# Demodulation sums by wide products and ScalarE square roots, contiguous skip products, scan steps released one by one, and a new order of work

**Profiler page.** One profiled execution on the slowest core, in us unless ns is written; L12 is line 12 of the kernel. 1 busy time (PEld: TensorE's weight loads), 2 busy tenths in 40 slices (PEclk: granted clock), 3 DMA queues, 4 the chain that ended last, 5 costly groups with the idle time before them and its releaser, 6 DMA issues.

```text
span 309.8 us, 5717 instructions; the slowest of 8 cores (306.4 to 309.8 us)
## 1 busy us (share of the span) xinstructions
PE 256.0 (83%) x1937; PEld 161.2 (52%) x1937; DVE 189.6 (61%) x353; ACT 124.6 (40%) x329; POOL 151.6 (49%) x167
## 2 busy tenths in 40 slices
PE   8998999400498579759999999899899999998894
PEld 3785885200043105415335476477555848896663
DVE  1665564200668566766768688677788866375763
ACT  1589996500467012012333141212253433344760
POOL 3167989999686454054052461646633213106212
PEclk9999995955556756975999999999999999999999
DMA  5991000000000000000000000000000001000001
GB/s 113 202 303 24 3 1 0 2 0 0 0 1 0 1 0 2 0 2 0 1 0 3 0 2 1 0 3 2 0 1 2 2 0 36 0 3 19 17 20 53
DMA packets 8396, 6.36 MB, mean 21 GB/s; under 512 B 5024, under 2 KB 7200, under 8 KB 8240
## 3 DMA queue, kind: packets, MB, share of 16 engines
q1 hardware_dynamic: 8368, 6.00, 7.5%
HBM read 4.95 MB, written 1.05 MB: 19 GB/s over the span
## 4 chain that ended last, share of the span: by engine, by line
PE 45%; DVE 22%; issue 17%; POOL 7%; ACT 5%; DVEq 1%; POOLq 0%; ACTq 0%
DVE g L1122 18%; PE ps_u L492 13%; PE ps L619 4%; PE ps L637 3%; PE ps_y L501 2%; PE ps L628 2%; PE ps L501 2%; PE ps L527 2%; PE ps_y L553 2%; PE ps L575 2%; PE ps L601 2%; ACT vbd L820 2%; PE ps L591 1%; ACT taps L721 1%; PE ps L471 1%
## 5 line engine op out<-in xcount | busy, mean ns | idle before, releaser
L1122 DVE CUSTOM_DVE_ANT_0 g<-ps_u,g,hi 128x512 f32<-128x512 f32 x126 | 102.0, 809 | 49.4 <-PE ps_u L492 34.4
L492 PE MATMUL ps_u<-xn,Wb 32*128 32x512 f32 x256 | 45.2, 778 | 40.2 <-DVE g L1122 39.7
L492 PEld LDWEIGHTS ps_u<-xn,Wb 32*128 32x128 f32 x256 | 12.4, 217 | 54.5 <-issue 54.1
L721 ACT ACTIVATE taps<-xr,cols 128x128 f32<-128x128 f32 x88 | 27.7, 391 | 20.8 <-POOL taps L283 20.3
L501 PE MATMUL ps<-g,cms 128*32 128x512 f32 x192 | 28.6, 683 | 0.4 <-DVE g L1122 0.4
L888 POOL TENSOR_TENSOR dmr<-dm,half_pow 128x160 f32<-128x160 f32 x1 | 25.9, 25852 | 0.0
L1073 DVE SCALAR_TENSOR_TENSOR nbA<-mvA,rsA 128x1 f32<-128x1 f32 x8 | 5.3, 665 | 23.8 <-POOL rsA L896 23.8
L277 POOL TENSOR_TENSOR xn<-z,rows 128x512 f32<-128x512 f32 x7 | 8.9, 1273 | 18.7 <-PE ps_u L492 18.7
L338 POOL TENSOR_TENSOR room<-room,x_all 128x256 f32<-128x256 f32 x7 | 6.0, 854 | 19.1 <-DVE room L1184 19.1
L331 POOL TENSOR_TENSOR x_all<-x_all,fu 128x256 f32<-128x256 f32 x8 | 5.8, 727 | 18.5 <-DVE fu L1175 18.5
L321 POOL TENSOR_TENSOR room<-qk_all,head_scale 128x512 f32<-128x512 f32 x12 | 12.5, 1058 | 4.7 <-PE ps L575 3.7
(11 more groups left out here) (214 smaller groups left out, 557.2 us busy)
## 6 DMA issues: line engine op xcount, KB each, us to landing
L1T<-L1T_dram SPq DMA_DIRECT2D x1, 1280.0 KB, 11.6
WinT<-WinT_dram SPq DMA_DIRECT2D x2, 512.0 KB, 7.0
out_dram<-room SPq DMA_DIRECT2D x8, 128.0 KB, 2.2
WoutT<-WoutT_dram SPq DMA_DIRECT2D x1, 512.0 KB, 12.2
x_all<-xT_dram SPq DMA_DIRECT2D x2, 256.0 KB, 11.3
x_all<-xT_dram SPq DMA_DIRECT2D x4, 64.0 KB, 3.7
rows<-ln_g_dram SPq DMA_DIRECT2D x1, 256.0 KB, 7.3
rows<-ln_b_dram SPq DMA_DIRECT2D x1, 256.0 KB, 8.5
```

Source lines behind the costliest of these rows:

```text
L492: mm = pe.matmul(ps_u[r][:, :], Wb[32 * r:32 * r + 32, n % 2, i, :], xn[32 * r:32 * r + 32, n % 2, :], start=True, stop=True)
L721: ins = act.activation(by_time(dst), split_time(xr[:, m, t0:t0 + T, :].rearrange("p t s -> p (t s)")), ACT.Identity, bias=col["conv_b"][:, ...
L1122: dve._custom_dve(bass.dve_ops.TENSOR_ADD_SAT, out=g[:, t % RING, :], in0=ps_u[t % UB][:, :], in1=before, s0=hi[:, at], s1=lo[:, at]).then ...
```

**Old kernel.**

| | us |
|---|---|
| median of 2 runs | 313.27 (312.16 to 314.39) |
| the profiled execution | 312.01 |
| span of its slowest core (core 5) | 309.8 |
| spans of the eight cores | 306.4 to 309.8 |
| busy in that span: PE, DVE, POOL, ACT | 256.0, 189.6, 151.6, 124.6 |
| TensorE's mean granted clock, by core | 0.884 to 0.928 of full speed |

**Reference program.**

```python
# layer 0: a state-space block
xr, gate = split(x @ W_in.T, 2);  xr = xr + cond[:, None, :]
xc = silu(causal_conv(xr, 4 taps) + b_conv)
xn = layernorm(xc) * ln_g + ln_b                     # 512 wide
Bm, Cm, dt = split(xn @ W_xproj.T, 3)                # 16 states
dt = tanh(dt @ W_dt.T + b_dt) * 0.01;  Ad = 1 - dt * tanh(A_log)
Bd = Bm * min(norm(xn), 1)
h = clip(h * Ad + Bd * xn, -10, 10);  y = C . h      # one step after another, 64 of them
x = x + ((y + D * xn) * silu(gate)) @ W_out.T
# layer 1: attention with modulated weights, 16 heads of 16
s1, s2 = cond[:, :256], cond[:, 256:]
z = normalise(x * s1)
dc(W, s) = rsqrt(W**2 @ s**2 + 1e-8)                 # five of them: q, k, v with s1, w, u with s2
q, k = (z @ Wq.T) * dc_q, (z @ Wk.T) * dc_k
v = (z @ Wv.T) * dc_v * s2
x = x + (softmax(q k / 4) v) @ Ww.T * dc_w + (v @ Wu.T) * dc_u
```

**Patch.**

1. `sum_squares` makes ten products instead of 20. The squared condition is now the stationary operand (16 columns padded with zeros to 32) and 256 columns of squared weights move. The weights q, k, v and w each have their own 32 output partitions; u follows on the first 32. The result comes out with sequences on partitions, so ACT copies it (two copies) and a new PE call `turn_sums` transposes it (four transposes).
2. POOL's `root_sums` is gone. ACT's `roots` copies the sums with their 1e-8 (two copies) and takes `Sqrt` of 128x160; DVE's `demodulate` begins with a reciprocal and four more instructions on 128x160, a Newton step, each waiting for the one before.
3. `project_u` reads `v_all` as it lies, sequence by sequence, where it read it time by time (a step of 64 values); `demodulate_skip` does the reordering when it reads the bank.
4. Each of the four matmuls of a spread increments the semaphore `u`, and `scan(n, t)` waits for its own one. The other users of `u` count in matmuls.
5. All four lists and the table of banks are new. `project_gate(4)` to `(7)`, `style(0)` and what hangs on it, and `project_u(0)` come earlier in the scan; on PE `project_in(6)`, `(7)` and `transpose_xc(2)` come behind the first spread. `sum_squares` moves from ahead of spread (0, 1) to ahead of spread (1, 0), with `turn_sums` ahead of (1, 2); `roots` stands on ACT between `decay(2)` and `bounds(2)`, `demodulate` on DVE between steps (1, 11) and (1, 12). The lead-in's `keep_busy` has 10 instead of 9 products, and three calls with 2, 10 and 1 are new behind `project_qk(7)`.

```diff
             def sum_squares():
                 pe.wait_ge(s["w_sq"], 2)
                 ps = claim("dsum", 0)
                 for w in range(5):
-                    for c in range(KC):
-                        for k in range(KC):
-                            mm = pe.matmul(ps[:, (w * KC + c) * SEQ:(w * KC + c + 1) * SEQ],
-                                           sq_l1[:, w, k, c * P:(c + 1) * P], sq_cond[:, (0 if w < 3 else KC) + k, :],
-                                           start=(k == 0), stop=(k == KC - 1))
+                    rows_of, half = slice(w % 4 * 32, w % 4 * 32 + 32), slice(w // 4 * DM, (w // 4 + 1) * DM)
+                    for k in range(KC):
+                        mm = pe.matmul(ps[rows_of, half], sq_cond[:, (0 if w < 3 else KC) + k, :], sq_l1[:, w, k, :],
+                                       start=(k == 0), stop=(k == KC - 1))
                 mm.then_inc(s["w_dsum"], 1)
+            def turn_sums():
+                pe.wait_ge(s["w_sums"], 1)
+                ps = claim("dsumt", 0)
+                for c in range(KC):
+                    pe.transpose(ps[:, c * P:(c + 1) * P], sums[:, c * P:(c + 1) * P], ident)
+                for c in range(KC):
+                    mm = pe.transpose(ps[:, DM + c * 32:DM + (c + 1) * 32], sums[0:32, DM + c * P:DM + (c + 1) * P],
+                                      ident[0:32, 0:32])
+                mm.then_inc(s["w_dsumt"], 1)
...
                 for r in range(UB):
-                    mm = pe.matmul(ps_u[r][:, :], Wb[32 * r:32 * r + 32, n % 2, i, :], xn[32 * r:32 * r + 32, n % 2, :],
-                                   start=True, stop=True)
-                mm.then_inc(s["u"], 1)
+                    pe.matmul(ps_u[r][:, :], Wb[32 * r:32 * r + 32, n % 2, i, :], xn[32 * r:32 * r + 32, n % 2, :],
+                              start=True, stop=True).then_inc(s["u"], 1)
...
                         mm = pe.matmul(ps[:, c * P:(c + 1) * P], L1T[:, 4, k, c * P:(c + 1) * P],
-                                       v_all[:, k, seqs(n), times(n)].rearrange("p b t -> p t b"), start=(k == 0), stop=(k == KC - 1))
+                                       v_all[:, k, seqs(n), times(n)], start=(k == 0), stop=(k == KC - 1))
...
             def take_sums():
                 act.wait_ge(s["w_dsum"], 1)
+                ps = product("dsum", 0)
+                act.activation(sums[:, 0:DM], ps[:, 0:DM], ACT.Copy)
+                act.activation(sums[0:32, DM:2 * DM], ps[0:32, DM:2 * DM], ACT.Copy).then_inc(s["w_sums"], 1)
+            def roots():
+                act.wait_ge(s["w_dsumt"], 1)
...
+                act.wait_ge(s["w_dsume"], 1)
                 flat = "p w c b -> p (w c b)"
+                act.activation(dmr[:, :, :, :].rearrange(flat), dm[:, :, :, :].rearrange(flat), ACT.Sqrt)\
+                    .then_inc(s["w_root"], 1)
...
-            def root_sums():
-                pool.wait_ge(s["w_dsume"], 1)
-                flat = "p w c b -> p (w c b)"
-                pool.tensor_tensor(dmr[:, :, :, :].rearrange(flat), dm[:, :, :, :].rearrange(flat),
-                                   half_pow[:, 0:1].to_broadcast([P, 5 * KC * SEQ]), ALU.pow).then_inc(s["w_root"], 1)
...
             def demodulate():
                 dve.wait_ge(s["w_root"], 1)
+                dve.reciprocal(root, root).then_inc(s["w_newton"], 1)
+                dve.wait_ge(s["w_newton"], 1)
+                dve.tensor_tensor(t, root, root, ALU.mult).then_inc(s["w_newton"], 1)
...
+                dve.tensor_tensor(root, root, t, ALU.mult).then_inc(s["w_newton"], 1)
+                dve.wait_ge(s["w_newton"], 5)
...
             def scan(n, t):
-                dve.wait_ge(s["u"], BURSTS * n + t // UB + 1)
+                dve.wait_ge(s["u"], step + 1)
...
             def demodulate_skip(n):
-                    product("skip", n)[:, 0:DM].rearrange("p (c t b) -> p c t b", c=KC, b=SPC),
+                    product("skip", n)[:, 0:DM].rearrange("p (c b t) -> p c t b", c=KC, b=SPC),
```

More of the change, by code:

```diff
@@ L658, in _ @@
-            weights(7); transpose_z(3); read_out(6, 0); project_qk(3); spread(6, 2); transpose_yg(5)
-            transpose_xm(4); project_v(3); project_out(5); spread(6, 3); transpose_v(0); transpose_v(1)
-            read_out(6, 1); read_out(6, 2); scores(0); spread(7, 0); transpose_z(4); project_u(3); project_qk(4)
-            transpose_p(0, 1); spread(7, 1); project_v(4); transpose_p(0, 0); transpose_xm(5); read_out(6, 3)
-            read_out(7, 0); scores(1); transpose_yg(6); spread(7, 2); transpose_z(5); weigh_v(0); project_qk(5)
@@ L663, in _ @@
-            transpose_o(0); project_v(5); transpose_p(1, 0); project_out(6); spread(7, 3); transpose_v(2)
-            transpose_v(3); transpose_xm(6); read_out(7, 1); transpose_p(1, 1); read_out(7, 2); weigh_v(1)
-            read_out(7, 3); transpose_o(1); project_w(0); scores(2); project_w(1); transpose_yg(7); transpose_z(6)
-            project_u(4); project_out(7); project_qk(6); transpose_xm(7); project_u(5); transpose_p(2, 1)
-            project_v(6); transpose_p(2, 0); transpose_z(7); scores(3); project_qk(7); weigh_v(2); transpose_p(3, 1)
@@ new lines, in _ @@
+            transpose_yg(1); spread(2, 2); weights(3); project_out(1); transpose_z(0); read_out(2, 1); spread(2, 3)
+            read_out(2, 2); project_v(0); project_qk(0); spread(3, 0); project_u(0); turn_bc(4); transpose_xc(6)
+            read_out(2, 3); transpose_xm(1); spread(3, 1); read_out(3, 0); project_gate(7); transpose_yg(2)
+            spread(3, 2); project_out(2); read_out(3, 1); weights(4); spread(3, 3); transpose_z(1); transpose_xm(2)
+            read_out(3, 2); project_qk(1); transpose_xc(7); spread(4, 0); project_v(1); transpose_z(2)
@@ new lines, in _ @@
+            read_out(3, 3); project_v(2); project_bc(5); spread(4, 1); project_bc(6); project_bc(7); turn_bc(5)
+            transpose_yg(3); read_out(4, 0); spread(4, 2); read_out(4, 1); project_out(3); spread(4, 3); weights(5)
+            read_out(4, 2); transpose_xm(3); project_u(1); spread(5, 0); project_u(2); transpose_z(3)
+            read_out(4, 3); spread(5, 1); read_out(5, 0); turn_bc(6); project_qk(2); transpose_yg(4); spread(5, 2)
+            read_out(5, 1); project_qk(3); project_v(3); spread(5, 3); weights(6); read_out(5, 2); scores(0)
@@ new lines, in _ @@
+            scores(1); project_out(6); spread(7, 1); read_out(7, 0); transpose_p(1, 1); transpose_xm(6)
+            transpose_p(1, 0); weigh_v(1); spread(7, 2); transpose_o(1); read_out(7, 1); transpose_z(6)
+            project_w(0); project_qk(6); scores(2); spread(7, 3); read_out(7, 2); transpose_p(2, 0); project_w(1)
+            project_v(6); project_u(3); project_u(4); read_out(7, 3); transpose_p(2, 1); project_u(5); scores(3)
+            transpose_yg(7); weigh_v(2); project_out(7); transpose_p(3, 1); transpose_p(3, 0); transpose_xm(7)
@@ new lines, in _ @@
+            project_u(6); weigh_v(3); transpose_o(2); transpose_z(7); project_w(2); project_qk(7); transpose_o(3)
+            project_v(7); project_w(3); keep_busy(2, 2); scores(4); keep_busy(3, 10); scores(5); transpose_p(4, 1)
+            transpose_p(4, 0); transpose_v(4); project_u(7); weigh_v(4); transpose_p(5, 1); transpose_p(5, 0)
+            transpose_o(4); scores(6); project_w(4); transpose_v(5); transpose_v(6); weigh_v(5); transpose_p(6, 1)
+            scores(7); transpose_o(5); transpose_p(6, 0); project_w(5); transpose_v(7); transpose_p(7, 1)
@@ new lines, in _ @@
+            root_front(7); widen_bc(5); gate(pool, 3); spread_c(5); scale_rows(5); lay_b(5); style(pool, 3)
+            shift(pool, 6); norm(6); root_style(3); gain(pool, 7); widen_bc(6); add_skip_product(pool, 1)
+            add_skip_product(pool, 2); skip(pool, 6); gate(pool, 4); spread_c(6); scale_rows(6); lay_b(6)
+            block_keys(pool, 0); block_keys(pool, 1); block_keys(pool, 2); style(pool, 4); gate(pool, 5)
+            shift(pool, 7); skip(pool, 7); norm(7); root_style(4); widen_bc(7); style(pool, 5); scale_rows(7)
```

273 lines of the change are left out of this document (137 added, 136 removed), and 20 rows, old and new, of the table BANKS.

**Outcome.** Run time went down by 11.2%.

The changed kernel takes **278.12 us** (median of 11 runs, 276.13 to 285.33), the kernel before, on the same chip, 313.14 (10 runs, 312.16 to 317.27). The ratio is 0.888, 95% interval 0.885 to 0.890: 35 us less. The forecast was 274 with a range of 262 to 291, so the time lies in the range and 4 us above the forecast.

What follows compares the result with a forecast made beforehand. A 22 us wait for POOL's power bounded the early scan, then the loop of steps and spread, then PE's own work. 309.8 - 22.0 - 1.6 - 7 - 1.5 - 7 + 2 - 1 = 271.7, plus 2.2 outside: 274 us, range 262 to 291.

Steps and rivals of the forecast that it cites:

- Gap, -22.0: Scan between steps (0, 8) and (0, 9): the power leaves POOL and the idle gap of 22.0 us goes.
- What replaces it: ACT's copies and square root, DVE's five instructions at 1.5 us; 0.3 to 1 us remain, counted in the scan's term.
- Sums, -1.6: Second spread: the sums of squares no longer hold it back, 2.56 us less 0.95 counted under the clock.
- clock, -7: Early tiles' spreads run at 2.4 instead of 1.2 GHz: 7 us less, ends -9 and 0.
- Increments, -1.5: Spreads: one increment per matmul lets the first step start earlier, 0.05 us in each of 32 bursts.
- The rival, 284: Increments follow one after another and the first comes no earlier, so each burst loses 0.26 us; chance 0.07.
- the sum of 278: Forecast total if each further increment costs 26.3 ns, 2.5 us more over 32 bursts instead of a gain.
- Tail, -7: Behind the scan: shorter skip products and work moved ahead, less busy-keeping products, give 7 us; ends -12.3 and -3.3.
- Lead-in, -1: Ahead of the first spread: fewer ACT instructions and two fewer PE projections give 1 us, between -3 and +2.
- The scan's five terms: Gap -22.0, sums -1.6, clock -7, increments -1.5, and +2 for work moved into the scan, Newton's step included.
- the clock stays low in the early tiles: Rival: early tiles' bursts gain PE work, but much is transposes and 16-column products; the 7 us not gained, 281; chance 0.15.

Runs made afterwards that it cites:

- The kernel with only the roots: Kernel before, with only the power moved from POOL to ACT's square root and DVE's Newton step; old lists, sums, skip products and increments: 296.72 us.
- the two kernels in pieces: Changed kernel with DVE's demodulation instructions spread over four pauses between bursts, 278.19 us; the same without Newton's four other instructions, 277.96 us.
- the residual later: Changed kernel with DVE's demodulation in pieces and residual(0) moved from behind step (1, 12) to behind (1, 15): 283.04 us.
- the fill in tiles 4 and 5: Changed kernel with nine more busy-keeping products on PE, three each in bursts (4, 2), (4, 3) and (5, 0): 277.96 us.

**Why the prediction was right, and where not.**

- **Gap, -22.0: right.** 22.0 by the rows, 22.0 in burst (1, 2) when the power was put back. The 22.9 of that run's time hold some 2.7 us of low clock behind the gap as well.
- **What replaces it: the step that was mis-sized.** I took 1.5 us for DVE's five instructions, 0.9 to 2.1. Under `demodulate` they take 1.14 + 0.33 + 0.33 + 0.24 + 1.27 = 3.3, the whole block 4.9, and burst (1, 2) is 3.3 longer than 5.22, not 0.3 to 1. I had scaled by width alone, which missed two things. A reciprocal is not a product: it takes 1.14 us by itself where a product of that width takes 0.33, so even with POOL idle the five take 2.4. And I left out what POOL does at the time. The Trainium skill ("SBUF — State Buffer", "SBUF: two separate sides") says that a VectorE instruction with two inputs in SBUF and a GpSimd instruction that reads SBUF lock each other out for a whole instruction. The rows agree: 0.33 us alone, 1.27 beside a POOL instruction of 1.27. The kernel with only the roots shows the same, three products at 1.24, 1.34 and 1.28. That the block costs less than it looks is shown by the two kernels in pieces. Of the two table loads each is 1.28 us, with ACT's next instruction right behind it (71.27), so the 5.3 us for the two that the forecast gave beside its own 2.6 are not seen. `bounds(2)`, at 71.51, was in time. That the loads cost nothing is not shown: no run takes them out alone, and with the residual later DVE waits 0.9 to 1.7 us on seven cores for POOL's `norm(3)`, whose inputs come out of ACT's list behind the second load.
- **Sums, -1.6, and clock, -7: right in sign, the cause only in part.** The products fell from 5.02 to 1.89 us. I had named the sums, the gap and PE's little work as what holds the clock down. The runs sort them out in part. Without the gap it stays at 0.76; with a gap and the new order it is low for one burst only; with the narrow sums it falls for two bursts in which PE is never idle. That PE's work per burst decides is the reading that is left for the tiles behind; it is argued from kernels that differ in their whole order, and only the fill in tiles 4 and 5 adds work to PE and changes nothing else.
- **Increments, -1.5: right in sign, half the size.** 0.07 us a burst where I took 0.05, but only in the bursts that wait for nothing else; 0.7 us in all from tile 2 on. The rival, 284, is out, and so is the sum of 278 that went by the Trainium skill's rule ("TensorE: Matmul & The Clock Gate", "The cost: per-tile semaphore tail"). That the time came out at 278 doesn't bear it out: taking the increments away made the bursts longer by 0.07. The first step waits for the first increment only, and it came 0.07 us earlier with three more behind it.
- **Tail, -7: right, 6.5.** The shorter products give 3.1 (in the old order) to 3.5 (in the new), near the 3.3 of the sum; the work moved ahead gives the rest, and the fill adds nothing to it.
- **Lead-in, -1: 2.8 on core 5.** Within its bounds of -3 to +2.
- **Scan.** The scan's five terms add to -30.1, 182.0 us on core 5; it took 183.5 there, and 184.8 in the middle of the eight cores of the second execution. That the sum came out so near is in part luck: the block was 2 to 3 us dearer than forecast and the increments gave 0.8 less, and what balanced them no run shows.
- **The 4 us above: the term of the clock, most of all on the slowest core.** The execution of before that I took, 309.8 us, was that of its slowest core, and I let that core gain 7 us of clock with nothing given back. In the changed kernel five of the eight cores have a dip in light bursts of tiles 4 and 5, where the clock of before was full, and each has one in tile 1. On core 5 of the second execution the scan takes 187.2 us, 5.2 above my 182.0. The first step is at 38.84 where I had 41.25, 2.4 less, and the tail is 0.3 longer: 271.7 becomes 274.8, and 274.9 was measured. Over ten executions the median core takes 273.4 and the slowest 275.8, and 2.3 more lie outside the span: 278.1. So of the 4 us some 1.7 are common to the cores and 2.4 are the slowest core's own. The rival "the clock stays low in the early tiles", 281, named the right engine; of its place tile 1 is left, where (1, 0) or (1, 1) takes 5.6 to 6.9 us instead of 5.2 on every core.

What stays open: why the clock of one core falls in burst (5, 1) and that of its neighbour, with the same instructions and waits, doesn't. The fill shows that more work of PE prevents it, not what decides between the cores. Open too is what binds bursts (1, 2) and (1, 3), ACT's two table loads included.

**What to carry to other kernels.**

Look first for one long instruction behind which a whole list stands: here it was 22 of the 35 us, and its price is read from two starts of the loop. Price what replaces it by its own kind of instruction, not by width alone. Where a loop leaves PE little to do, moving later work into it can pay twice, once where it stood and once through the clock; but a kernel on eight cores is as slow as its unluckiest core, so a sum made on one core needs a term for that, and curing one dip on one core needn't move the time. Before you cut an engine's block apart, see what another engine does under it. And read a loss on several cores: the one core looked at first may be the one that lost least.

**What the runs showed of the hardware.**

- A two-input DVE product of 128x160 took 0.33 us alone and 1.24 to 1.34 beside POOL's sums and products of 128x512; even 128x32 went from 0.19 to 1.15. The multiply-and-add with one input (line 1041) was held too, 1.20 instead of 0.24 on core 0 of the second execution. The reciprocal of 128x160 took 1.14 us with or without POOL.
- Twenty products of 16 columns (x40) took 4.6 to 5.9 us and left the next spread at 1.2 GHz, once with PE busy for all of the next 7.20 us at a clock of 0.50; ten of 256 columns, side by side, took 1.89 and left it at 2.4.
- Products of eight records with a moving side taken out of order took 1.93 us, in order 1.13, with the same number of columns.
- Cores that run one list differ in their granted clock: burst (5, 1) took 5.22 us on six cores, 6.11 and 8.44 on the others of one execution.
